# One attention turn in another order: score pairs, full-array scores, products and transposes on TensorE, output extremes on VectorE, weight split on ScalarE

## The chip, the cores and the metric

The kernel runs on the 8 cores of one Trainium2 chip, the same program on each core. The metric is the device time of the slowest core in microseconds (us). Before the change it is 883.55 us, the median of 3 runs (881.64 to 884.59).

A core has five engines that run side by side and meet only at semaphores. TensorE (PE in the profile; its weight loads are PEld) multiplies matrices into the accumulation memory PSUM. VectorE (DVE), ScalarE (ACT) and GpSimd (POOL) work on the results, and SyncE (SP) issues the transfers. Each engine takes its instructions strictly in the order in which they are written, so an instruction that waits holds up everything written behind it on that engine.

## The reference

The program is one encoder layer over 32 images of 256 by 256: an edge filter makes 256 tokens of 256 channels for each image, then attention with fake quantization, a layer norm, a mixture of experts, and a second layer norm. The change lies in the attention.

```python
xq = fake_quant(x, axis=-1)
wq = fake_quant(qkv_w, axis=0)
qkv = xq @ wq.T + qkv_b
...                                  # 16 heads of 16 channels
attn = jnp.einsum('bhnd,bhmd->bhnm', fake_quant(q), fake_quant(k)) * scale
attn = jax.nn.softmax(attn, axis=-1)
out = jnp.einsum('bhnm,bhmd->bhnd', attn, fake_quant(v))
out = out.transpose(0, 2, 1, 3).reshape(B, N, C)
oq = fake_quant(out)                 # one minimum and maximum over all images
return oq @ pw.T + proj_b
```

Because `fake_quant(out)` needs the extremes of the attention's output over all 32 images, every core computes the attention of all 32, and goes on to the experts with its own 4.

## The kernel before

The attention is a loop of 32 turns, one image in each (n in the code). A turn has 16 slots, one for each head of the **next** image: the scores S of image n+1 are made in turn n (LEAD = 16), while the transposed scores ST, the exponentials, the products with V and the output transposes of image n run.

What one head or group costs each engine:

- **Scores and their maxima.** TensorE writes S of one head, 256 by 256, into one of two PSUM tiles (`pS`). VectorE reduces it to the negated row maximum (`reduce`, L1144). A score may start only when the reduce of the score two slots earlier has ended (`S_room`, L926), since only two tiles exist. Heads 0 and 2 of a group of four are made from 32 rows of the array (`S_and_ST`, L990) and share a slot with two heads of transposed scores; heads 1 and 3 are made on the full 128 rows (`S_full`, L946), from a copy of Q that a transfer has placed apart.
- **The maxima go back into Q.** GpSimd splits the maxima of 8 heads into two bf16 parts (`max_parts`, L852 to L861), TensorE transposes them (`Z`, L957), VectorE adds them to Q (`addq`, L1147). From this qT and K TensorE makes the transposed scores.
- **Exponentials and products.** ScalarE turns each pair of transposed scores into probabilities (`exps`, L1081). TensorE multiplies them with V (`PV`, L1004: 4 products on 32 columns of the array each; two PV calls make a group g of four heads). After two groups ScalarE copies the outputs out of PSUM (`evac`, L1090), TensorE transposes them (`R`, L1019), and VectorE takes reciprocals of the denominators (`denominators`), the maximum (`most`) and the minimum (`least`) of 16 columns. The transposes Z and R share the PSUM tile `pM`, so a Z also waits until `least` has read the R before it (L962).
- **Weight split.** From turn 6 to 18 the attention also prepares the experts' weights: ScalarE casts one piece (`hi`, L1111), and GpSimd subtracts it from the original (`lo`, L908). The first piece is the small router; the other 12 are 128 by 1152. On GpSimd the `lo` of turn n stands directly ahead of `max_parts(n + 1, 1)`, which feeds `Z(n + 1, 1)` in slot 4 of the next turn.

The order in each engine's program is written out by hand. On TensorE the list `order` (L1040) maps a slot to its work: an even entry is a score pair with transposed scores, an odd one a full-array score followed by a PV. R stands in slots 0 and 8, Z in slots 4 and 12. On VectorE each slot has its reduce first; `addq` stands in slots 5 and 13, the denominators and `most` in slots 1 and 9, `least` in slots 2 and 10. HEADS (L41) says which head of a group a slot's score belongs to, so that row scores get heads 0 and 2 and full-array ones heads 1 and 3. In turns 0 and 1 a filler matmul (`busy`, L935) stands ahead of each score.

Of the kernel before, what the change touches and what calls it, by code (L numbers as in the profile page):

```python
# [37 lines left out]
DIRECT = [*range(OWN), B - 2, B - 1]  # L38
LATER = [n for n in range(B) if n not in DIRECT]
BATCHES = [LATER[8 * b:8 * b + 8] for b in range(4)]  # L40
HEADS = [2, 1, 0, 3, 2, 0, 1, 3, 2, 1, 0, 3, 2, 1, 0, 3]  # L41


class Chain:
# [50 lines left out]
def build(nc, x, scharr, qkv_w, qkv_b, qkv_b_col, proj_w, proj_b_col, router_t, e_bias, gate_t, up_t, down_t, out):  # L95
# [10 lines left out]
    with ExitStack() as whole:  # L106
# [622 lines left out]
        with ExitStack() as at:  # L729
# [42 lines left out]
            with nc.Block() as block:  # L772
# [139 lines left out]
                def _(pe):  # L912
# [70 lines left out]
                    def ST(n, g, h2):  # L983
                        ST_room(n, g, h2)
                        for kt in range(2):
                            for j in range(2):
                                last = ST_part(n, g, h2, kt, j)
                        last.then_inc(s_st, 1)

                    def S_and_ST(ahead, c, n, g, h2):  # L990

                        S_room(ahead, c)
                        if n < WARM:
                            busy(c)
                        S_half(ahead, c, 0)
                        ST_room(n, g, h2)
                        for j in range(2):
                            ST_part(n, g, h2, 0, j)
                        S_half(ahead, c, 1).then_inc(s_S, 1)
                        for j in range(2):  # L1000
                            last = ST_part(n, g, h2, 1, j)
                        last.then_inc(s_st, 1)
# [34 lines left out]
                    pe.wait_ge(s_rows, 2)  # L1037
                    nc.tensor.transpose(pM[:, 0:6], ext_rows, ident[0:6, 0:6]).then_inc(s_all, 1)
                    keep_clock(nc, 18, pST[0][:, 0, :, :], identb, pint[:, :, :])
                    order = [0, 1, 2, 3, 4, 6, 5] + list(range(7, 16))  # L1040
                    for c in range(LEAD):
                        if c >= 6 and HEADS[c] in Q_only:
                            S_full(0, c)
# [5 lines left out]
                    for n in range(B):  # L1049
                        for slot in range(16):  # L1050
                            ahead, c = n + (slot + LEAD) // 16, (slot + LEAD) % 16
                            k = order[slot]
                            if k % 2 == 0:
                                if ahead < B:
                                    S_and_ST(ahead, c, n, k // 4, k // 2 % 2)
                                else:
                                    ST(n, k // 4, k // 2 % 2)
                            elif ahead < B:
                                S_full(ahead, c)
                            if k % 2 == 1 and k > 3:  # L1060
                                PV(n, k // 4 - 1, k // 2 % 2)
                            elif k % 2 == 1 and n > 0:
                                PV(n - 1, 3, k // 2)
                            elif k % 2 == 1:
                                keep_clock(nc, 2, pO[:, :, :], identb, pint[:, :, :])
                            if slot in (0, 8) and n > 0:
                                R(n - 1, slot // 8)
                            if slot == 4:
                                Z(n, 1)
                            if slot == 12 and n + 1 < B:  # L1070
                                Z(n + 1, 0)
                            if slot == 14 and n == B - 1:
                                R(n, 0)
# [5 lines left out]
                @block.scalar  # L1079
                def _(act):  # L1080
                    def exps(n, g):  # L1081
                        for h2 in range(2):
                            act.wait_ge(s_st, 8 * n + 2 * g + h2 + 1)
                            if 4 * n + g >= 2:

                                act.wait_ge(s_pv, 4 * n + g - 1)
                            nc.scalar.activation(pr_[g % 2][:, 2 * h2:2 * h2 + 2, :, :], pST[h2][:, :, :, :], ACT.Exp,  # L1087
                                                 scale=esc[:, 0:1]).then_inc(s_exp, 1)

                    def evac(n, h):  # L1090
                        act.wait_ge(s_pv, 4 * n + 2 * h + 2)
                        if n > 0:
                            act.wait_ge(s_r, 2 * n + h - 1)
                        nc.scalar.copy(ot[h][:, :, :], pO[:, :, :]).then_inc(s_ot, 1)  # L1094

                    act.wait_ge(s_rnd, 1)
                    nc.scalar.activation(Q[0][:, 0::2, :], raw[0][:, 0:2, :], ACT.Identity, bias=ownm[:, 0:1],
                                         scale=own1[:, 0:1]).then_inc(s_k0, 1)
                    act.wait_ge(s_qsc, 1)
                    for n in range(B):  # L1100
                        exps(n, 0)
                        if n > 0:
                            evac(n - 1, 1)
                        exps(n, 1)
                        exps(n, 2)
                        evac(n, 0)
                        k = n - SPLIT_FROM
                        if 0 <= k < len(pieces):
                            raw_, hi, _, _, cols = pieces[k]
                            act.wait_ge(s_sl, 16 * (k + 1))  # L1110
                            nc.scalar.copy(flat(hi)[:, cols], flat(raw_)[:, cols]).then_inc(s_whi, 1)  # L1111
                        exps(n, 3)
                    evac(B - 1, 1)

                @block.vector
                def _(dve):
# [84 lines left out]
                    for n in range(B):  # L1201
                        for slot in range(16):
                            if n + 1 < B:
                                reduce(n + 1, slot)
                            if n > 0:
                                h = slot // 8
                                if slot in (1, 9):
                                    denominators(n - 1, h)
                                    if n - 1 in DIRECT:
                                        norm(n - 1, h)  # L1210
                                    else:
                                        most(n - 1, h)
                                if slot in (2, 10):
                                    if n - 1 in DIRECT:
                                        minimum(n - 1, h)
                                    else:
                                        least(n - 1, h)
                            if slot == 5:
                                addq(n, 1)
                            if slot == 6:  # L1220
                                for b in range(len(BATCHES)):
                                    if n == BATCHES[b][-1] + 3 or n == B - 1 == BATCHES[b][-1] + 2:
                                        extremes(b)
                            if slot == 13 and n + 1 < B:
                                addq(n + 1, 0)
# [654 lines left out]
```

## Time and profile before

| | |
|---|---|
| median of 3 runs | 883.55 us (881.64 to 884.59) |
| the profiled execution | 882.54 us, span of its slowest core 880.8 us |
| spans of the 8 cores | 874.7 to 880.8 us |
| granted TensorE clock | 0.995 to 0.998 of full speed on all cores |
| PE busy | 830.1 us, 94% of the span |
| DVE busy | 683.7 us, 78% |
| ACT busy | 523.0 us, 59% |
| POOL busy | 429.6 us, 49% |

The profiled execution was taken on the slowest core. Its span goes from the first to the last instruction; the execution's time is 1.7 us longer. Busy matmul time is the time between a matmul's issue and its modelled end, and matmuls overlap, so a busy PE isn't a PE at its peak. The attention's turns lie between 283 and 690 us of the span. A timeline row gives the start of an instruction (or of several like it that follow each other without a gap) in us from the span's start, its length, the engine, the source line, the operation, what it writes and reads, how many there are, and in brackets the idle time of the engine just before it and what ended it.

### The profile page before, as it was taken

The numbers are of one execution on the slowest core, as the hardware profiler recorded it, in microseconds if no ns is written. First come the engines' busy times: TensorE is split into PE (matmuls) and PEld (weight loads), VectorE is DVE, ScalarE is ACT, GpSimd is POOL, SyncE is SP. The second block draws the span as 40 slices with busy tenths as digits, with TensorE's granted clock in tenths as the row PEclk, the third lists the DMA queues.
The fourth block names the chain that finished last, engine by engine and source line by source line (L and its number), as shares of the span: only waits on it lengthen the run. The fifth ranks groups of instructions, "written<-read, shape, count | busy, mean of one in ns | idle before, by whom it ended". The sixth has DMA issues, their size and how long they took to land. (4 is left out here: it accounts for less than half of the span.)

```text
span 880.8 us, 19621 instructions; the slowest of 8 cores (874.7 to 880.8 us)
## 1 busy us (share of the span) xinstructions
PE 830.1 (94%) x7440; PEld 532.2 (60%) x7440; DVE 683.7 (78%) x1476; ACT 523.0 (59%) x685; POOL 429.6 (49%) x592
## 2 busy tenths in 40 slices
PE   5899999999998999999999999999999799999996
PEld 5899999788873333333333333333333368888885
DVE  3787667498998899999999999999998444455334
ACT  3444444698941777778887887777778232242221
POOL 4248322255656454477777765654551133323323
PEclk9999999999999999999999999999999999999998
DMA  7665553188772323432332122212200101211221
GB/s 197 201 207 179 180 180 109 41 302 310 287 269 94 113 85 124 139 111 101 135 112 72 57 85 85 85 47 82 86 13 1 49 6 65 62 38 51 92 65 36
DMA packets 30892, 100.32 MB, mean 114 GB/s; under 512 B 4144, under 2 KB 6320, under 8 KB 30672
## 3 DMA queue, kind: packets, MB, share of 16 engines
q1 hardware_dynamic: 30800, 99.08, 34.3%
q8 instruction: 60, 0.98, 0.5%
q14 instruction: 32, 0.26, 0.1%
HBM read 67.54 MB, written 27.33 MB: 108 GB/s over the span
## 5 line engine op out<-in xcount | busy, mean ns | idle before, releaser
L1144 DVE TENSOR_REDUCE neg_max<-pS 128x2 f32<-128x512 f32 x512 | 334.3, 685 | 17.7 <-PE pS L953 6.2
L1087 ACT ACTIVATE probs<-pST,exp_scale 128x1024 f32<-128x1024 f32 x256 | 279.6, 1118 | 101.8 <-PE pST L980 101.5
L1014 PE MATMUL pO<-probs,V 128*32 128x256 f32 x2048 | 163.2, 391 | 1.1 <-ACT ot L1094 1.1
L932 PE MATMUL pS<-K,Q 32*128 32x256 bf16 x516 | 100.7, 273 | 8.0 <-DVE neg_max L1144 2.0
L953 PE MATMUL pS<-K 128*128 128x256 bf16 x508 | 98.8, 276 | 9.9 <-DVE neg_max L1144 6.5
L1389 POOL TENSOR_TENSOR prod_lo<-raw,prod_hi 128x512 fp32r<-128x512 f32 x36 | 46.7, 1298 | 110.8 <-ACT prod_hi L1458 110.8
L980 PE MATMUL pST<-qT,K 32*128 32x256 bf16 x1024 | 100.1, 272 | 0.0
L932 PEld LDWEIGHTS pS<-K,Q 32*128 32x128 bf16 x516 | 30.1, 92 | 106.0 <-DVE neg_max L1144 64.9
L277 POOL TENSOR_TENSOR gray_lo<-gray,gray_hi 128x516 fp32r<-128x516 f32 x32 | 41.7, 1302 | 82.4 <-ACT gray_hi L316 82.4
L1474 ACT ACTIVATE K<-pG 128x512 f32<-128x512 f32 x36 | 21.5, 597 | 98.5 <-PE pG L1563 98.5
L859 POOL TENSOR_SCALAR neg_max_parts<-neg_max 128x16 bf16<-128x16 f32 x64 | 16.6, 260 | 128.5 <-DVE neg_max L1144 128.5
L400 DVE CUSTOM_DVE_ANT_0 edges_T<-gx 128x256 f32<-128x256 f32 x64 | 43.6, 713 | 42.6 <-ACT gx L309 42.4
L1014 PEld LDWEIGHTS pO<-probs,V 128*32 128x32 f32 x2048 | 40.6, 108 | 55.2 <-issue 52.9
L454 PE MATMUL pc<-band_hi,gray_hi 128*128 128x260 f32 x384 | 59.5, 292 | 13.7 <-ACT gray_hi L316 10.8
L953 PEld LDWEIGHTS pS<-K 128*128 128x128 bf16 x508 | 34.6, 97 | 56.6 <-DVE neg_max L1144 54.6
L1798 DVE TENSOR_TENSOR K<-K,weight_of_expert 128x512 f32<-128x512 f32 x30 | 20.8, 693 | 60.9 <-ACT K L1474 60.8
L818 POOL TENSOR_SCALAR raw<-raw,qkv_inv 128x512 f32<-128x512 f32 x94 | 63.9, 688 | 0.1
L316 ACT CAST gray_hi<-gray 128x516 fp32r<-128x516 f32 x32 | 20.0, 624 | 70.5 <-PE pc L454 50.7
L454 PEld LDWEIGHTS pc<-band_hi,gray_hi 128*128 128x128 f32 x384 | 52.9, 196 | 13.8 <-issue 13.8
L674 POOL TENSOR_TENSOR pair_excess<-qk 128x512 f32<-128x512 f32 x32 | 42.3, 1322 | 38.8 <-DVE qkv_neg_min L648 31.4
L454 PE MATMUL pc<-band_lo,gray_hi 128*128 128x260 f32 x384 | 58.1, 288 | 0.0
L454 PE MATMUL pc<-band_hi,gray_lo 128*128 128x260 f32 x384 | 58.1, 288 | 0.0
(294 smaller groups left out, 1860.4 us busy)
## 6 DMA issues: line engine op xcount, KB each, us to landing
xin<-x SPq DMA_DIRECT2D x32, 768.0 KB, 5.1
raw<-qkv_scratch SPq DMA_DIRECT2D x32, 768.0 KB, 4.5
qkv_scratch<-qk SPq DMA_DIRECT2D x16, 1024.0 KB, 4.8
qkv_scratch<-vt SPq DMA_DIRECT2D x16, 512.0 KB, 5.6
weight_of_expert<-expert_weights_scratch SPq DMA_DIRECT2D x30, 256.0 KB, 3.2
K<-Q SPq DMA_DIRECT2D x64, 64.0 KB, 2.0
gate_raw<-gate_t SPq DMA_DIRECT2D x4, 576.0 KB, 5.4
up_raw<-up_t SPq DMA_DIRECT2D x4, 576.0 KB, 5.4
```

Source lines behind the costliest of these rows:

```text
L277: nc.gpsimd.tensor_tensor(gl[a][:, :, :], gray[a][:, :, :], gh[a][:, :, :].bitcast(F32), ALU.subtract).then_inc(s_gl[a], 1)
L400: nc.vector.tensor_tensor_reduce(hT[:, k, i * CH + a * N:i * CH + a * N + N], gx[m][:, 0, :], gx[m][:, 1, :], 1.0, -BIG, ALU.add, ALU.max, ...
L454: last = nc.tensor.matmul(pc[m][:, :, 126 * t:126 * t + 130], x_[a][:, t, k * P + dx:k * P + dx + P], w_[:, dx, :, 2 - 2 * t:132 - 2 * t], ...
L674: nc.gpsimd.tensor_tensor(o, first, second, ALU.subtract).then_inc(s_dif, 1)
L818: nc.gpsimd.tensor_scalar(raw[r][:, 2 * t:2 * t + 2, :], raw[r][:, 2 * t:2 * t + 2, :], qinv[:, t:t + 1], MAGIC, ALU.mult, ALU.add).then_i ...
L932: return nc.tensor.matmul(pS[c % 2][:, qt, :], Q[r][rows, g, qt * P:qt * P + P], K[r][rows, g, :], start=True, stop=True)
L953: last = nc.tensor.matmul(pS[c % 2][:, qt, :], Q_only[head_of(c)][n % 2][:, c // J, qt * P:qt * P + P], K[n % 3][:, c // J, :], start=True ...
L980: return nc.tensor.matmul(pST[h2][:, j, kt, :], K[r][rows, g, kt * P:kt * P + P], qT[r][rows, g, :], start=True, stop=True)
L1014: last = nc.tensor.matmul(pO[32 * j:32 * j + 32, g % 2, :], V[r][:, kt, 8 * (g // 2) + 2 * j + g % 2, :], pr_[g % 2][:, j, kt, :], start=( ...
L1087: nc.scalar.activation(pr_[g % 2][:, 2 * h2:2 * h2 + 2, :, :], pST[h2][:, :, :, :], ACT.Exp, scale=esc[:, 0:1]).then_inc(s_exp, 1)
L1144: nc.vector.tensor_reduce(nm[n % 2][:, :, h], pS[c % 2][:, :, :], AXX, ALU.max, negate=True).then_inc(s_red, 1)
L1389: nc.gpsimd.tensor_tensor(pl[q % 3][:, :], prod[q % 2][:, :], ph[q % 3][:, :].bitcast(F32), ALU.subtract).then_inc(s_plo, 1)
```

## The change

It changes the order in which the instructions of a turn stand on TensorE, VectorE and ScalarE. No instruction is added or taken away in the steady turns.

```diff
-HEADS = [2, 1, 0, 3, 2, 0, 1, 3, 2, 1, 0, 3, 2, 1, 0, 3]
+HEADS = [2, 0, 1, 3, 1, 2, 0, 3, 2, 1, 0, 3, 2, 1, 0, 3]
+ROW_SLOTS = (0, 1, 5, 6, 8, 10, 12, 14)
+PV_SLOTS = (2, 3, 5, 7, 10, 11, 13, 15)
...
-                    order = [0, 1, 2, 3, 4, 6, 5] + list(range(7, 16))
...
-                            k = order[slot]
-                            if k % 2 == 0:
+                            if slot in ROW_SLOTS:
+                                k = ROW_SLOTS.index(slot)
                                 if ahead < B:
-                                    S_and_ST(ahead, c, n, k // 4, k // 2 % 2)
+                                    S_and_ST(ahead, c, n, k // 2, k % 2)
                                 else:
-                                    ST(n, k // 4, k // 2 % 2)
+                                    ST(n, k // 2, k % 2)
                             elif ahead < B:
                                 S_full(ahead, c)
-                            if k % 2 == 1 and k > 3:
-                                PV(n, k // 4 - 1, k // 2 % 2)
-                            elif k % 2 == 1 and n > 0:
-                                PV(n - 1, 3, k // 2)
-                            elif k % 2 == 1:
-                                keep_clock(nc, 2, pO[:, :, :], identb, pint[:, :, :])
+                            if slot in PV_SLOTS:
+                                k = PV_SLOTS.index(slot)
+                                if k >= 2:
+                                    PV(n, k // 2 - 1, k % 2)
+                                elif n > 0:
+                                    PV(n - 1, 3, k)
+                                else:
+                                    keep_clock(nc, 2, pO[:, :, :], identb, pint[:, :, 0:256])
...
                         evac(n, 0)
+                        exps(n, 3)
                         k = n - SPLIT_FROM
                         if 0 <= k < len(pieces):
                             raw_, hi, _, _, cols = pieces[k]
                             act.wait_ge(s_sl, 16 * (k + 1))
                             nc.scalar.copy(flat(hi)[:, cols], flat(raw_)[:, cols]).then_inc(s_whi, 1)
-                        exps(n, 3)
...
                                 h = slot // 8
-                                if slot in (1, 9):
+                                if slot in (0, 8):
                                     denominators(n - 1, h)
```

With A for a score pair with transposed scores, F for a full-array score, C for a PV, and R and Z for the transposes, the slots of a turn read so:

| slot | 0 | 1 | 2 | 3 | 4 | 5 | 6 | 7 | 8 | 9 | 10 | 11 | 12 | 13 | 14 | 15 |
|---|---|---|---|---|---|---|---|---|---|---|---|---|---|---|---|---|
| before | A R | F C | A | F C | A Z | A | F C | F C | A R | F C | A | F C | A Z | F C | A | F C |
| now | A R | A | F C | F C | F Z | A C | A | F C | A R | F | A C | F C | A Z | F C | A | F C |

The order on three engines, word for word. First TensorE from the last PV of a turn on, before: `pS<-K,Q` with `pST<-qT,K` is a score pair with transposed scores, `pS<-K` a full-array score, `pO<-probs,V` a PV, `pM<-ident,ot` the R.

```order
1339 L1014 MATMUL pO<-probs,V 32x256 x4
1340 L932 MATMUL pS<-K,Q 128x256
1341 L980 MATMUL pST<-qT,K 128x256 x2
1342 L932 MATMUL pS<-K,Q 128x256
1343 L980 MATMUL pST<-qT,K 128x256 x2
1344 L1029 MATMUL pM<-ident,ot 128x128 x4
1345 L953 MATMUL pS<-K 128x256 x2
1346 L1014 MATMUL pO<-probs,V 32x256 x4
1347 L932 MATMUL pS<-K,Q 128x256
1348 L980 MATMUL pST<-qT,K 128x256 x2
1349 L932 MATMUL pS<-K,Q 128x256
1350 L980 MATMUL pST<-qT,K 128x256 x2
```

The same place now:

```order
1340 L1016 MATMUL pO<-probs,V 32x256 x4
1341 L934 MATMUL pS<-K,Q 128x256
1342 L982 MATMUL pST<-qT,K 128x256 x2
1343 L934 MATMUL pS<-K,Q 128x256
1344 L982 MATMUL pST<-qT,K 128x256 x2
1345 L1031 MATMUL pM<-ident,ot 128x128 x4
1346 L934 MATMUL pS<-K,Q 128x256
1347 L982 MATMUL pST<-qT,K 128x256 x2
1348 L934 MATMUL pS<-K,Q 128x256
1349 L982 MATMUL pST<-qT,K 128x256 x2
1350 L955 MATMUL pS<-K 128x256 x2
1351 L1016 MATMUL pO<-probs,V 32x256 x4
```

The second score pair has moved from slot 2 to slot 1, directly behind R, and the full-array scores with the first two PVs follow it.

VectorE from one `addq` (`qT<-pM,Q`) to the next, before: `neg_max<-pS` is the reduce, the RECIPROCAL the denominators, and the two reduces of `pM` are `most` and `least`.

```order
610 L1154 TENSOR_TENSOR qT<-pM,Q 128x512
611 L1144 TENSOR_REDUCE neg_max<-pS 128x2 x4
612 L1165 RECIPROCAL K<-pM 128x16
613 L1183 TENSOR_REDUCE K<-pM 128x16
614 L1144 TENSOR_REDUCE neg_max<-pS 128x2
615 L1186 TENSOR_REDUCE K<-pM 128x16
616 L1144 TENSOR_REDUCE neg_max<-pS 128x2 x3
617 L1154 TENSOR_TENSOR qT<-pM,Q 128x512
```

The same place now:

```order
610 L1157 TENSOR_TENSOR qT<-pM,Q 128x512
611 L1147 TENSOR_REDUCE neg_max<-pS 128x2 x3
612 L1168 RECIPROCAL K<-pM 128x16
613 L1186 TENSOR_REDUCE K<-pM 128x16
614 L1147 TENSOR_REDUCE neg_max<-pS 128x2 x2
615 L1189 TENSOR_REDUCE K<-pM 128x16
616 L1147 TENSOR_REDUCE neg_max<-pS 128x2 x3
617 L1157 TENSOR_TENSOR qT<-pM,Q 128x512
```

The reciprocal and `most` stand one reduce earlier, directly behind the reduce of the slot in which R is made; `least` stays.

ScalarE around the cast of a weight piece (`up_hi<-up_raw`; in the profile's turns `down_hi` and `gate_hi` too), before: `probs` are the exponentials, two of them a group, `ot<-pO` the copies of the outputs.

```order
244 L1094 COPY ot<-pO 128x512
245 L1087 ACTIVATE probs<-pST,exp_scale 128x1024 x4
246 L1094 COPY ot<-pO 128x512
247 L1111 CAST up_hi<-up_raw 128x1152
248 L1087 ACTIVATE probs<-pST,exp_scale 128x1024 x4
249 L1094 COPY ot<-pO 128x512
```

The same place now:

```order
248 L1097 COPY ot<-pO 128x512
249 L1090 ACTIVATE probs<-pST,exp_scale 128x1024 x2
250 L1115 CAST up_hi<-up_raw 128x1152
251 L1090 ACTIVATE probs<-pST,exp_scale 128x1024 x2
252 L1097 COPY ot<-pO 128x512
```

The cast stood between the copy of the first outputs and the last two exponentials of its turn; it now stands behind these two, ahead of the next turn's first exponentials. On GpSimd and SyncE the order is as it was.

## Rows read from the trace of the kernel before

**Rows 1.** The page: busy tenths of TensorE in 40 slices, and the reduces' group

```profile
PE   5899999999998999999999999999999799999996
...
L1144 DVE TENSOR_REDUCE neg_max<-pS 128x2 f32<-128x512 f32 x512 | 334.3, 685 | 17.7 <-PE pS L953 6.2
```

**Rows 2.** Timeline of TensorE: first score of turn 0 and of two turns in a row

```profile
283.39 0.28 PE L932 MATMUL pS<-K,Q 32*128 32x256 bf16 x1
...
411.78 0.26 PE L932 MATMUL pS<-K,Q 32*128 32x256 bf16 x1
...
424.40 0.26 PE L932 MATMUL pS<-K,Q 32*128 32x256 bf16 x1
```

**Rows 3.** The same view inside that turn: R, full-array score, PV, later slots

```profile
412.23 0.66 PE L1029 MATMUL pM<-ident,ot 128*128 128x128 f32 x4
412.72 0.38 PE L953 MATMUL pS<-K 128*128 128x256 bf16 x2
413.03 0.64 PE L1014 MATMUL pO<-probs,V 128*32 128x256 f32 x8
413.60 0.28 PE L932 MATMUL pS<-K,Q 32*128 32x256 bf16 x1
...
416.45 0.39 PE L953 MATMUL pS<-K 128*128 128x256 bf16 x2 [0.20 <-DVE neg_max L1144]
```

**Rows 4.** Timeline of VectorE in the same turn, slots 1 to 5

```profile
413.14 0.69 DVE L1144 TENSOR_REDUCE neg_max<-pS 128x2 f32<-128x512 f32 x1 [0.21 <-PE pS L953]
413.75 0.25 DVE L1165 RECIPROCAL K<-pM 128x16 f32<-128x16 f32 x1
...
414.19 0.68 DVE L1144 TENSOR_REDUCE neg_max<-pS 128x2 f32<-128x512 f32 x1
414.78 0.41 DVE L1186 TENSOR_REDUCE K<-pM 128x16 f32<-128x256 f32 x1
415.11 1.88 DVE L1144 TENSOR_REDUCE neg_max<-pS 128x2 f32<-128x512 f32 x3
416.91 0.41 DVE L1154 TENSOR_TENSOR qT<-pM,Q 128x512 bf16<-128x512 bf16 x1
```

**Rows 5.** Timeline of TensorE in the last turn, which makes no scores

```profile
677.32 0.39 PE L980 MATMUL pST<-qT,K 32*128 32x256 bf16 x4
677.64 0.66 PE L1029 MATMUL pM<-ident,ot 128*128 128x128 f32 x4
678.23 0.64 PE L1014 MATMUL pO<-probs,V 128*32 128x256 f32 x8
678.80 0.39 PE L980 MATMUL pST<-qT,K 32*128 32x256 bf16 x4
679.12 0.64 PE L1014 MATMUL pO<-probs,V 128*32 128x256 f32 x8
...
680.01 0.40 PE L967 MATMUL pM<-identb,neg_max_parts 128*128 128x128 bf16 x4
680.40 0.39 PE L980 MATMUL pST<-qT,K 32*128 32x256 bf16 x4
```

**Rows 6.** Timeline of ScalarE around a weight piece

```profile
408.80 0.58 ACT L1094 COPY ot<-pO 128x512 f32<-128x512 f32 x1
409.26 1.16 ACT L1111 CAST down_hi<-down_raw 128x1152 fp32r<-128x1152 f32 x1
410.31 3.14 ACT L1087 ACTIVATE probs<-pST,exp_scale 128x1024 f32<-128x1024 f32 x3
414.07 1.11 ACT L1087 ACTIVATE probs<-pST,exp_scale 128x1024 f32<-128x1024 f32 x1 [0.62 <-PE pST L980]
```

**Rows 7.** Timeline of GpSimd behind that piece

```profile
410.51 2.64 POOL L908 TENSOR_TENSOR down_lo<-down_raw,down_hi 128x1152 fp32r<-128x1152 f32 x1 [2.62 <-ACT down_hi L1111]
413.12 0.26 POOL L859 TENSOR_SCALAR neg_max_parts<-neg_max 128x16 bf16<-128x16 f32 x1
413.46 0.27 POOL L861 TENSOR_TENSOR neg_max_parts<-neg_max,neg_max_parts 128x16 bf16<-128x16 f32 x1
```

## The prediction

> **What bounds the kernel now.** I read the page first. Its busy tenths [rows 1] show TensorE at 9 through the whole attention, so the reader could think that it's full there. I then read the timeline of TensorE over a few turns. A turn's first score comes at 411.78 and the next turn's at 424.40, so a turn takes 12.62 us [rows 2]; from 283.39, where turn 0 begins, to 677.32, where the last one does [rows 2, 5], 31 turns take 393.9 us, 12.7 each, so nearly all are like this one. Inside the turn TensorE stops though it's busy by the page: the full-array score of slot 6 starts at 416.45 after 0.20 us of waiting for a reduce [rows 3]. The timeline of VectorE shows the other side: at 413.14 a reduce has waited 0.21 us for a score, while between 415.11 and 416.91 three reduces stand back to back [rows 4]. So neither engine is full. With two score tiles between them they wait for each other in turns: VectorE starves where TensorE runs R or a PV, TensorE where VectorE runs the extra `least` and `addq`. What one turn costs is set by how these pieces alternate, and that is what the change moves.
>
> The Trainium skill, Trainium Kernel Development and Optimization (Performance Expectations, "Reading a trace"), says that busy matmul time is a bad measure of how near a kernel is to the limit, because matmuls are pipelined. Taking the 9s at face value, a new order could give nothing in the turns and the sum below would lose its whole gain; by the rule they prove nothing, and the 0.20 us wait agrees with the rule.
>
> **The prices.** A is a score pair with transposed scores, F a full-array score, C a PV. Start to start on TensorE: A to R 0.32, A to C 0.32 (678.80 to 679.12), R to C 0.59, Z to A 0.39 [rows 5]; R to F 0.49, F to C 0.31, C to the next 0.57; slot 0's own A to R 0.45 (411.78 to 412.23) [rows 2, 3]. A to C is new in the steady turns and the last turn has it. R to A and F to A have no row: R to F and R to C bound R to A at 0.49 and 0.59, I take 0.59, a change of shape like R to C. The 0.10 between those two is what a change of shape costs, so F to A is like F to C, 0.32, and F to Z, without such a change, 0.22; between 0.2 and 0.4 for both keeps every end. On VectorE: a reduce may start 0.43 after its score (412.72 to 413.14), the next follows 0.60 later, its end is 0.685 after its start [rows 1, 4], and the waiting score starts 0.06 after that end (the second of the three reduces at 415.11 ends at 416.39, slot 6 starts at 416.45 [rows 3, 4]). Reciprocal and `most` take 0.44 together, `least` 0.33; `addq` is as long as `least` and gets 0.33 [rows 4].
>
> **The walk over a turn.** With these prices and the new order, in us from the first score. TensorE: slot 0 at 0, R 0.45, slot 1 1.04, slot 2 1.36, its PV 1.68. VectorE: reduce 0 at 0.45, the denominators wait for R (0.66 long) until 1.15, reduce 1 at 1.59, ending 2.28. That wait is new, 0.1 us long; behind it stand `most` and all later reduces, and TensorE waits for the reduces. Slot 3 could start at 2.25 and starts at 2.34 behind reduce 1. Then PV 2.66, slot 4 3.23, Z 3.45, slot 5 3.86 (behind reduce 3), PV 4.18, slot 6 4.75, slot 7 5.07, PV 5.39, slot 8 5.99 (behind reduce 6), R 6.31, slot 9 6.80, slot 10 7.19, PV 7.51, slot 11 8.23 (behind reduce 9), PV 8.55, slot 12 9.12, Z 9.44, slot 13 9.76, PV 10.08, slot 14 10.65, slot 15 10.97, PV 11.29, and the next turn's first score 11.89, behind reduce 14. VectorE idles about 0.2 us in all of it: its own work is 16 reduces, two lots of 0.77 and two `addq`, 11.8 us, which is the floor. The same walk over the old order ends 0.13 short of the 12.62 in the rows, so I add 0.1: **12.0 us, 0.62 less per turn**. Bounds: 11.8 by VectorE's floor; at the dear end, if the six new hand-overs cost 0.1 more each, about 12.4.
>
> Where I cost an edit at nothing: the PV of slot 5 needs the copy of the outputs before it. PV 3 starts at 2.66 and is 0.64 long, the copy 0.58 [rows 3, 6], so it's done near 3.9, ahead of 4.18; late, it would cost its lateness. Exponentials run earlier or at the same distance from their users. The new HEADS order puts head 1 two slots earlier in the start before turn 0 and swaps one filler, and turn 0's fillers read the same 512 columns as before: at most one slot of 0.6 us either way.
>
> **The weight split.** It's moved on one engine and felt on another. Before, the cast starts at 409.26, 10.10 us into its turn (which begins at 411.78 − 12.62 = 399.16), and is 1.16 long; GpSimd's `lo` starts at 410.51 and `max_parts` directly behind it, at 413.12, with its second part at 413.46 for 0.27 [rows 6, 7]. It's done at 413.73, and Z of slot 4 comes 1.5 us later at about 415.3, so the `lo` is hidden. Now the cast stands behind the last exponential. That one starts 0.47 after slot 14's transposed scores (413.60 to 414.07 shows this distance), ScalarE is free for the cast 1.02 later (three exponentials take 3.14, one 1.11), the cast takes 1.16, `lo` follows 0.09 later and holds GpSimd 2.61, `max_parts` takes 0.34 and 0.27, and Z could start some 0.08 after it [rows 3, 6, 7]: 6.04 from slot 14 to the next turn's Z. Slot 14 stands at 10.65, so Z comes at 16.69, which is 4.7 into the next turn; its place is 3.45. **Z waits 1.2 us.** Behind it on TensorE stand slot 5's pair, the PV and every later score; VectorE's reduce 5 waits for them, and behind it `addq`, so nothing fills the gap. Behind `max_parts` on GpSimd stand the next K, Q and V, which are needed a turn later, so they cost nothing; likewise the next turn's first exponential starts 0.7 us late and its PV is far off. SyncE's transfers that wait for Q and V start about 3 us later and have most of a turn left.
>
> A slow turn is then the loop from Z to slot 14 and back: with VectorE caught up, from Z slot 5 0.39, slot 8 2.49, slot 10 3.70, slot 11 4.74, slot 12 5.63, slot 13 6.27, slot 14 7.16; plus 6.04 gives **13.2 us, 0.58 more than before**. The code has 12 pieces of full size (the router's is small), so 12 slow turns, 8 to 19. The cover that is lost is GpSimd's 1.5 us of slack.
>
> **The sum.** Turns 2 to 30 are 29: 17 x −0.62 = −10.5, 12 x +0.58 = +7.0. In turns 0 and 1 a filler stands ahead of each score and TensorE is closer to full: −0.1 each. In the last turn the copy of the outputs can start some 0.4 us earlier: −0.4. In all −4.1 us. The profiled execution's 882.5 (span 880.8 and 1.7 around it) becomes 878.4; the median of the runs, 883.55, stands 1.0 above that execution, so I forecast 879.4 for the runs.
>
> **Rivals.** First, the new order gains less in a normal turn, because TensorE takes over as the bound: with 12.2 to 12.3 instead of 12.0 the 17 turns give −5.4 to −7.1 and the sum is −1 to +1: about 883.5. For it: TensorE's own path in the new order is 11.4 to 11.5, close to VectorE's 11.8, and two hand-overs have no row. Against it: A to C, the one used twice, has a row at 0.32.
>
> Second, on the other side, the chain through GpSimd is longer than 6.04. Its place is the stretch from the last exponential to Z. No row shows Z following GpSimd closely, spans on GpSimd are rough, and `lo` now runs beside other work. It decides from 0.35 us on (12 x 0.93 = 11.2, the whole gain). With 0.9 more the slow turns take 14.1, 12 x 1.48 = +17.8 against −11.1: 890. Against it: other engines follow each other by 0.06 to 0.09 in these rows, and `lo` ran 2.64 beside reduces already.
>
> Third, the stall doesn't show, because something I haven't seen gives GpSimd its input earlier: then all 29 turns gain, −18.6: 865. The program order speaks against it; only the time of the cast could.
>
> **The numbers.** My forecast of 879, with its own range of 874 to 882, has 0.55; little gain (883.5) 0.23; the longer chain (890) 0.14; no stall (865) 0.08. The range of 869 to 888 leaves out most of the last and the dear half of the second. For this kernel 0.3% (2.7 us) is about what runs can tell from no change: faster than 880.9 takes most of my forecast's chance and the case without a stall, 0.60; within 0.3% 0.26; slower 0.14.
>
> **What will show it.** First scores of two turns 12.0 apart in turns 21 to 30 would bear out the walk, and a wait of a score of slot 3 and 11 for reduces of about 0.1 its details. In turns 8 to 19 first scores 13.2 apart, TensorE waiting about 1.2 us at Z for `max_parts`, and `max_parts` directly behind `lo` would bear out the split. Equal lengths of all turns would prove the second half wrong; a normal turn above 12.3 the first.

## The result, and the profile after

| | before | after |
|---|---|---|
| median of 11 runs each | 884.31 us | 881.62 us |
| ratio, with its 95% interval | | 0.9971 (0.9959 to 0.9984) |
| the profiled execution, span of its slowest core | 882.54, 880.8 us | 881.46, 879.7 us |
| a normal turn (5 to 7, 21 to 29 without 22 and 27) | 12.62 us | 12.02 us |
| a turn with a weight piece (8 to 19 without 14) | 12.62 us | 13.14 us |
| first to last `addq` of the attention | 398.4 us | 395.6 us |

The change gains 2.7 us of 884. It's the difference of two larger sums: most turns are 0.60 shorter, and twelve are 0.52 longer. The 883.55 of the section on the time before was the median of the first 3 of these 11 runs. A median here and in the table of the experiments is over all executions of a kernel, while a ratio leaves out those in which one die ran at a lower granted clock; one execution of the kernel before at 896.18 us, with 0.96 to 0.98 on all cores of the chip of the first four experiments, is still in their ratios and widens the intervals. The lengths of turns in this and later tables go from the `addq` in slot 13 of the turn before to the one in the turn's own slot 13.

In the code the attention's lines have moved down by two or three: `reduce` is now L1147, `addq` L1157, the full-array score L955, the score pair L934, PV L1016, Z L969, R L1031, the cast L1115, `lo` L910. The page after, busy tenths of TensorE in 40 slices and the group of the reduces (busy time and mean, then the idle time before them and what ended it):

```profile
PE   4899999999998999998988989999999899999996
...
L1147 DVE TENSOR_REDUCE neg_max<-pS 128x2 f32<-128x512 f32 x512 | 327.6, 682 | 18.9 <-PE pS L934 16.1
```

Beside [rows 1] nearly nothing has changed: the 9s stand where they stood, with four more 8s, between 396 and 528 us, where the slow turns lie, and the reduces are as long as before. The turns have to be looked at one by one. TensorE in a normal turn after, timeline (start, length, engine, line, operation, out<-in, and in brackets the idle time before it), from the first score of one turn to that of the next; rows that the text doesn't use are left out:

```profile
603.94 0.26 PE L934 MATMUL pS<-K,Q 32*128 32x256 bf16 x1
...
604.39 0.66 PE L1031 MATMUL pM<-ident,ot 128*128 128x128 f32 x4
604.98 0.28 PE L934 MATMUL pS<-K,Q 32*128 32x256 bf16 x1
...
605.30 0.39 PE L955 MATMUL pS<-K 128*128 128x256 bf16 x2
605.62 0.64 PE L1016 MATMUL pO<-probs,V 128*32 128x256 f32 x8
606.26 0.39 PE L955 MATMUL pS<-K 128*128 128x256 bf16 x2
...
607.39 0.39 PE L969 MATMUL pM<-identb,neg_max_parts 128*128 128x128 bf16 x4
607.79 0.28 PE L934 MATMUL pS<-K,Q 32*128 32x256 bf16 x1
...
612.22 0.39 PE L955 MATMUL pS<-K 128*128 128x256 bf16 x2
...
615.96 0.26 PE L934 MATMUL pS<-K,Q 32*128 32x256 bf16 x1
```

615.96 − 603.94 is 12.02, where [rows 2] have 12.62. The R to A that no row of before showed is 604.39 to 604.98, 0.59. VectorE in the same turn:

```profile
603.11 1.98 DVE L1147 TENSOR_REDUCE neg_max<-pS 128x2 f32<-128x512 f32 x3
605.08 0.26 DVE L1168 RECIPROCAL K<-pM 128x16 f32<-128x16 f32 x1
605.25 0.36 DVE L1186 TENSOR_REDUCE K<-pM 128x16 f32<-128x256 f32 x1
605.53 1.27 DVE L1147 TENSOR_REDUCE neg_max<-pS 128x2 f32<-128x512 f32 x2
606.72 0.41 DVE L1189 TENSOR_REDUCE K<-pM 128x16 f32<-128x256 f32 x1
607.05 1.88 DVE L1147 TENSOR_REDUCE neg_max<-pS 128x2 f32<-128x512 f32 x3
608.85 0.41 DVE L1157 TENSOR_TENSOR qT<-pM,Q 128x512 bf16<-128x512 bf16 x1
```

No row shows a wait of 0.1 us or more: the 0.21 us of [rows 4] are gone, and each row starts where the one before ends (a length holds some overlap with the next). Start to start, short waits remain: the three reduces from 603.11 to 605.08 take 1.97, those from 607.05 to 608.85, which wait for nothing, 1.80. So VectorE waits 0.17 us there, for the score of slot 0 and for R, and another 0.05 behind slot 8. The windows of 590 to 610 us, where no weight piece is left, put a number on it. Columns: the stretch, its length, the busy time of PE, PEld, DVE, ACT and POOL with instruction counts, granted clock, DMA share, GB/s. First before, then after:

```profile
590.00:610.00 20.00, 19.00 (x233) 7.16 (x232) 19.05 (x40) 14.83 (x16) 12.39 (x23) 1.00 0.25 66
```

```profile
590.00:610.00 20.00, 19.79 (x242) 7.74 (x242) 19.99 (x41) 16.15 (x17) 11.31 (x20) 1.00 0.17 53
```

By these lengths VectorE idles 0.95 of 20 us before and TensorE 1.00; after, VectorE 0.01 and TensorE 0.21. Both are close to full, so the windows don't tell which of them bounds the turn; the last two experiments do.

A turn with a weight piece shows the other half. TensorE in turn 12 after, from its first score, then GpSimd and ScalarE over the same stretch:

```profile
437.60 0.26 PE L934 MATMUL pS<-K,Q 32*128 32x256 bf16 x1
...
440.82 0.39 PE L955 MATMUL pS<-K 128*128 128x256 bf16 x2
442.26 0.40 PE L969 MATMUL pM<-identb,neg_max_parts 128*128 128x128 bf16 x4 [1.05 <-POOL neg_max_parts L863]
442.59 0.28 PE L934 MATMUL pS<-K,Q 32*128 32x256 bf16 x1
...
450.74 0.26 PE L934 MATMUL pS<-K,Q 32*128 32x256 bf16 x1
```

```profile
438.98 2.64 POOL L910 TENSOR_TENSOR up_lo<-up_raw,up_hi 128x1152 fp32r<-128x1152 f32 x1 [3.82 <-ACT up_hi L1115]
441.60 0.26 POOL L861 TENSOR_SCALAR neg_max_parts<-neg_max 128x16 bf16<-128x16 f32 x1
441.94 0.27 POOL L863 TENSOR_TENSOR neg_max_parts<-neg_max,neg_max_parts 128x16 bf16<-128x16 f32 x1
```

```profile
436.75 1.11 ACT L1090 ACTIVATE probs<-pST,exp_scale 128x1024 f32<-128x1024 f32 x1 [0.26 <-PE pST L982]
437.76 1.14 ACT L1115 CAST up_hi<-up_raw 128x1152 fp32r<-128x1152 f32 x1
```

The cast stands behind the last exponential, `lo` directly behind the cast, `max_parts` directly behind `lo` as in [rows 7], but now Z waits for it, 1.05 us. Z comes 442.26 − 437.60 = 4.66 us into the turn instead of the normal turn's 607.39 − 603.94 = 3.45. VectorE can't fill the gap:

```profile
443.01 0.69 DVE L1147 TENSOR_REDUCE neg_max<-pS 128x2 f32<-128x512 f32 x1 [1.02 <-PE pS L934]
```

### The profile page after: what moved, and what is told of

The parts are those of the page before. It is cut to its first block and busy times, and to the rows that moved or that the text cites. A ratio compares the mean times of both kernels' runs of the same rounds, so it can differ in the third digit from the quotient of the medians.

```text
span 879.7 us, 19622 instructions; the slowest of 8 cores (871.3 to 879.7 us)
## 1 busy us (share of the span) xinstructions
PE 828.1 (94%) x7441; PEld 534.3 (61%) x7441; DVE 681.9 (78%) x1476; ACT 531.1 (60%) x685; POOL 429.6 (49%) x592
## 5 line engine op out<-in xcount | busy, mean ns | idle before, releaser
L1147 DVE TENSOR_REDUCE neg_max<-pS 128x2 f32<-128x512 f32 x512 | 327.6, 682 | 18.9 <-PE pS L934 16.1
L1016 PE MATMUL pO<-probs,V 128*32 128x256 f32 x2048 | 163.0, 391 | 0.9 <-ACT ot L1097 0.9
L955 PE MATMUL pS<-K 128*128 128x256 bf16 x506 | 98.7, 277 | 5.0 <-DVE neg_max L1147 2.1
L934 PE MATMUL pS<-K,Q 32*128 32x256 bf16 x518 | 101.2, 273 | 1.8 <-DVE neg_max L1147 0.6
L934 PEld LDWEIGHTS pS<-K,Q 32*128 32x128 bf16 x518 | 32.3, 92 | 83.1 <-DVE neg_max L1147 53.1
L1016 PEld LDWEIGHTS pO<-probs,V 128*32 128x32 f32 x2048 | 40.6, 108 | 55.2 <-issue 48.8
L955 PEld LDWEIGHTS pS<-K 128*128 128x128 bf16 x506 | 32.0, 97 | 69.2 <-DVE neg_max L1147 65.4
```

Source lines behind the costliest of these rows:

```text
L934: return nc.tensor.matmul(pS[c % 2][:, qt, :], Q[r][rows, g, qt * P:qt * P + P], K[r][rows, g, :], start=True, stop=True)
L955: last = nc.tensor.matmul(pS[c % 2][:, qt, :], Q_only[head_of(c)][n % 2][:, c // J, qt * P:qt * P + P], K[n % 3][:, c // J, :], start=True ...
L1016: last = nc.tensor.matmul(pO[32 * j:32 * j + 32, g % 2, :], V[r][:, kt, 8 * (g // 2) + 2 * j + g % 2, :], pr_[g % 2][:, j, kt, :], start=( ...
L1147: nc.vector.tensor_reduce(nm[n % 2][:, :, h], pS[c % 2][:, :, :], AXX, ALU.max, negate=True).then_inc(s_red, 1)
```

## The experiments

The theory is the prediction's: the TensorE order and VectorE's denominators shorten every turn, and the cast, put behind the last exponential, makes Z late through GpSimd's queue in twelve turns. Rivals: the late cast hurts through ScalarE itself, not through GpSimd; and of the parts of the order, one alone brings the gain. Nine kernels take these apart. Each ratio is against the kernel before on the same chip.

| run | normal turn | turns 8 to 19 | median, us | ratio (95%) |
|---|---|---|---|---|
| after | 12.02 | 13.14 | 881.62 | 0.9971 (0.9959 to 0.9984) |
| new order, cast in its old place | 12.02 | 12.02 | 867.21 | 0.9771 (0.9688 to 0.9855) |
| before, cast moved alone | 12.62 | 13.35 | 893.99 | 1.0086 (1.0052 to 1.0121) |
| after, `lo` one turn later | 12.02 | 12.02 | 869.76 | 0.9793 (0.9723 to 0.9862) |
| before, denominators moved alone | 12.33 | 12.33 | 877.26 | 0.9888 (0.9804 to 0.9972) |
| TensorE's order alone | 12.56 | 12.56 | 882.44 | 0.9986 (0.9974 to 0.9998) |
| denominators and product slots | 12.02 | 12.02 | 867.79 | 0.9825 (0.9807 to 0.9842) |
| denominators and row slots | 12.45 | 12.45 | 876.73 | 0.9937 (0.9918 to 0.9956) |
| before, more work for VectorE | 12.82 | 12.82 | 890.13 | 1.0078 (1.0062 to 1.0094) |
| new order, old cast, more work for VectorE | 12.60 | 12.60 | 885.88 | 1.0018 (1.0002 to 1.0034) |

### The cast

**The changed kernel with the cast back in its place.**

```diff
                         evac(n, 0)
-                        exps(n, 3)
                         k = n - SPLIT_FROM
...
                             nc.scalar.copy(flat(hi)[:, cols], flat(raw_)[:, cols]).then_inc(s_whi, 1)
+                        exps(n, 3)
```

> The new order on TensorE and VectorE with the weight cast back ahead of the last two exponentials. My theory (the cast's late place delays max_parts on GpSimd and so Z): all turns 12.0 us, none at 13.1, Z of slot 4 without a wait; 12 x 1.1 = 13 us less than the changed kernel, about 868 us. Rival (the 13.1 us turns are made by something else that the weight pieces do, such as GpSimd's subtraction running beside VectorE, wherever the cast stands): turns 8 to 19 stay near 13.1, about 881 us.

Turns 8 to 19 are as long as the others. The median is 14.4 us below the changed kernel's 881.62, on another chip; 12 x 1.12 = 13.4 of it is the twelve turns. GpSimd and Z in this kernel:

```profile
431.70 2.63 POOL L910 TENSOR_TENSOR up_lo<-up_raw,up_hi 128x1152 fp32r<-128x1152 f32 x1 [2.52 <-ACT up_hi L1114]
434.31 0.26 POOL L861 TENSOR_SCALAR neg_max_parts<-neg_max 128x16 bf16<-128x16 f32 x1
434.65 0.27 POOL L863 TENSOR_TENSOR neg_max_parts<-neg_max,neg_max_parts 128x16 bf16<-128x16 f32 x1
```

```profile
436.14 0.39 PE L969 MATMUL pM<-identb,neg_max_parts 128*128 128x128 bf16 x4
```

`max_parts` still stands directly behind `lo`, but ends at 434.92, and Z starts 1.2 us later without a wait. The late cast uses up this 1.2 and makes Z wait 1.05 more.

**The kernel before with the cast moved alone.**

```diff
                         evac(n, 0)
+                        exps(n, 3)
                         k = n - SPLIT_FROM
...
-                        exps(n, 3)
```

> The kernel before with the weight cast alone moved behind the last two exponentials. My theory: twelve turns of about 13.3 instead of 12.6 us, 12 x 0.7 = +8 us, about 892 us, with a wait of about 0.7 us at Z for max_parts. Rival (the late cast only hurts together with the new order): no change, 884 us.

The twelve turns take 13.35, 0.73 more each; the kernel is slower. The same wait at Z, in the old order, is longer than the 0.7 that was expected; the turn pays 0.73 of the 1.13 and makes up the rest elsewhere:

```profile
434.15 0.40 PE L967 MATMUL pM<-identb,neg_max_parts 128*128 128x128 bf16 x4 [1.13 <-POOL neg_max_parts L861]
```

**The changed kernel, cast late, with `lo` taken a turn later.** The cast keeps its new place; GpSimd takes each piece a turn after it was cast, when it needs to wait for nothing.

```diff
-                        k = n - SPLIT_FROM
+                        k = n - SPLIT_FROM - 1
                         if 0 <= k < len(pieces):
                             raw_, hi, lo, _, cols = pieces[k]
                             pool.wait_ge(s_whi, k + 1)
```

> The changed kernel with the cast where the change put it, but GpSimd's subtraction of each weight piece a turn later, behind two more max_parts. My theory (GpSimd's queue is what carries the delay): all turns 12.0 us, about 868 us. Rival (ScalarE's queue carries it: the cast stands ahead of the next turn's exponentials and starts them 0.7 us late): turns 8 to 19 stay at 13.1, about 881 us.

```profile
431.33 2.64 POOL L910 TENSOR_TENSOR gate_lo<-gate_raw,gate_hi 128x1152 fp32r<-128x1152 f32 x1
...
435.40 0.26 POOL L861 TENSOR_SCALAR neg_max_parts<-neg_max 128x16 bf16<-128x16 f32 x1 [1.43 <-DVE neg_max L1147]
```

These rows of GpSimd show `lo` done 1.4 us before the maxima that `max_parts` needs, and the twelve turns are 12.02 again though the cast is as late as in the changed kernel. So the cost goes by GpSimd's queue, as predicted; on ScalarE itself the late cast costs the turn nothing.

### The order

**The denominators alone.** The kernel before with `denominators` in slots 0 and 8:

```diff
-                                if slot in (1, 9):
+                                if slot in (0, 8):
                                     denominators(n - 1, h)
```

> The kernel before with VectorE's denominators and output maxima alone one slot earlier. My theory (the turn is set by how VectorE's and TensorE's pieces alternate, so part of the gain is VectorE's): about 12.3 us a turn, -0.3 x 29 = -9 us, about 875 us. Rival (the gain is TensorE's order alone): 12.6 us a turn, 884 us. Second rival (the early denominators wait for R and cost): above 12.6.

**TensorE's order alone.** The new order with the cast in its old place, and the denominators back:

```diff
-                                if slot in (0, 8):
+                                if slot in (1, 9):
                                     denominators(n - 1, h)
```

> TensorE's new order alone: VectorE's denominators back in slots 1 and 9, the weight cast back in its old place. My theory (the gain is shared: the walk with these places gives 12.44 us a turn, because VectorE starves in slot 1 behind R again): about -0.18 x 29 = -5 us against the kernel before, about 879 us. Rival (TensorE's order is the whole gain and the denominators' move nothing): 12.0 us a turn, about 868 us.

A normal turn falls by 0.29 with the denominators alone and by 0.06 with TensorE's order alone, but by 0.60 with both. The first alone brings half of the gain, the second a tenth. VectorE shows why TensorE's order needs the other: in its run alone, rows of VectorE read

```profile
602.58 0.69 DVE L1147 TENSOR_REDUCE neg_max<-pS 128x2 f32<-128x512 f32 x1 [0.31 <-PE pS L934]
603.19 0.25 DVE L1168 RECIPROCAL K<-pM 128x16 f32<-128x16 f32 x1
...
608.75 0.69 DVE L1147 TENSOR_REDUCE neg_max<-pS 128x2 f32<-128x512 f32 x1 [0.20 <-PE pS L955]
```

The reduce of slot 1 waits for a score that R has delayed, and the denominators, which need only R, stand behind that reduce instead of in its wait.

**The products and the denominators, without the rows.** The new order with the cast in its old place, but the row slots and the head of a turn as before:

```diff
-HEADS = [2, 0, 1, 3, 1, 2, 0, 3, 2, 1, 0, 3, 2, 1, 0, 3]
-ROW_SLOTS = (0, 1, 5, 6, 8, 10, 12, 14)
+HEADS = [2, 1, 0, 3, 2, 0, 1, 3, 2, 1, 0, 3, 2, 1, 0, 3]
+ROW_SLOTS = (0, 2, 4, 5, 8, 10, 12, 14)
```

> Row scores and heads in the old slots, the products in the new ones, the denominators early, the weight cast in its old place. My theory (what counts on TensorE is that no full-array score with a PV stands where VectorE has nothing left, so the products' slots carry TensorE's part, and the walk gives 12.0 us): about 867 us, as with the new row slots. Rival (the pairing of the row scores in slots 0 and 1 and 5 and 6 carries it): 12.3 us a turn as with the denominators alone, about 877 us.

**The rows and the denominators, without the products.** The new order with the cast in its old place, but the PVs in their old slots:

```diff
-PV_SLOTS = (2, 3, 5, 7, 10, 11, 13, 15)
+PV_SLOTS = (1, 3, 6, 7, 9, 11, 13, 15)
```

> The new order with the cast in its old place (e1), and the products alone back in their old slots 1, 3, 6, 7, 9, 11, 13, 15; the row slots, the head of a turn and the denominators stay as the change has them. If the product slots carry TensorE's part of the gain, as the run with the old row slots suggests, a normal turn falls back to between e4's 12.33 us (denominators alone) and the 12.62 of before: about 12.4 us, some 878 us in all. If it is the pairing of rows with full-array scores that carries it, the turn stays at 12.02 and the time at e1's 867. Both theories have turns 8 to 19 no longer than the others, since the cast stands in its old place.

With the products in their new slots the turn is 12.02 whichever slots the rows have; with the products in their old ones it's 12.45, which is no better than the denominators alone (12.33). TensorE's part of the gain is in the product slots. The new row slots and HEADS are worth nothing that shows in a normal turn. VectorE's rows with the products in their old slots show what these cost:

```profile
598.62 1.46 DVE L1147 TENSOR_REDUCE neg_max<-pS 128x2 f32<-128x512 f32 x2
600.00 0.41 DVE L1189 TENSOR_REDUCE K<-pM 128x16 f32<-128x256 f32 x1
...
602.45 2.12 DVE L1147 TENSOR_REDUCE neg_max<-pS 128x2 f32<-128x512 f32 x3
604.49 0.25 DVE L1168 RECIPROCAL K<-pM 128x16 f32<-128x16 f32 x1
```

The two reduces of slots 1 and 2 take 1.38 (598.62 to 600.00), where two take 1.20 when nothing is waited for; a PV stands between their scores. The three up to that of slot 8, whose score stands behind the PVs of slots 6 and 7, take 2.04 (602.45 to 604.49) instead of 1.80. With the products in the new slots the same two places take 1.19 (605.53 to 606.72) and 1.85 (609.18 to 611.03).

### Who bounds the new order

**More work for VectorE.** Two reduces of 256 elements, whose results nobody uses, in slot 6 of every turn, in the kernel before and in the new order with the cast in its old place. The edit is the same in both (the tile `extra_max` for the results is left out here):

```diff
                             if slot == 6:
+                                for e in range(2):
+                                    nc.vector.reduce_max(idle[:, 4 * n + 2 * e:4 * n + 2 * e + 2], ident[:, :].unsqueeze(1).broadcast_to([P, 2, P]), AXX)
```

> The kernel before with two more reduces of 256 elements on VectorE in slot 6 of every turn, whose result nobody uses. My theory (before the change VectorE has idle time behind slot 6, in slots 8 and 9, that takes most of it in): a turn grows by about 0.2 us for some 0.6 us of added work, +6 us, about 890 us. Rival (VectorE was the bound already): +0.6 us a turn, +18 us, about 902 us.

> The new order with the weight cast in its old place, and the same two more reduces on VectorE in slot 6 of every turn. My theory (in the new order VectorE is never idle for long, so it's the bound): a turn grows by the whole added work, about 0.6 us, +18 us, about 885 us. Rival (TensorE is the bound of the new order, or both still wait for each other): +0.2 us a turn, about 873 us.

The pair takes 0.66 of VectorE's time in the kernel before (600.77 to 601.43):

```profile
600.77 0.73 DVE L1223 TENSOR_REDUCE extra_max<-ident 128x2 f32<-128x256 f32 x2
601.43 1.87 DVE L1145 TENSOR_REDUCE neg_max<-pS 128x2 f32<-128x512 f32 x3
```

There a turn grows by 0.20, in the new order by 0.58, nearly the whole pair. So the old order has slack for two thirds of it, and the new one for almost nothing: VectorE's work sets the length of a turn there. In that run VectorE has no idle time by its lengths and TensorE 0.55 of 20 us:

```profile
590.00:610.00 20.00, 19.45 (x239) 7.63 (x236) 20.00 (x42) 15.56 (x17) 10.87 (x20) 1.00 0.16 47
```

No run adds work to TensorE, so how much slack TensorE has in the new order isn't shown.

The new order with the cast in its old place (867.21 us) is faster than both kernels. So is the run with the denominators and the product slots (867.79 us on another chip), and the two can't be told apart: their normal turns are equal. Only a part of this gain is in the change as it was made.

## Why the prediction came out

The forecast was 879.4 with −4.1 us; measured are 881.62 and −2.7, on the side that was forecast, by the mechanism that was forecast, and short by a third of the gain. Of the 2.2 us between 879.4 and 881.62, 0.8 is the median before, which rose from 883.55 to 884.31 with more runs, and 1.4 the gain. The forecast's own range of 874 to 882 holds 881.62, near its upper end. Of the prediction's three outcomes it's "within 0.3%", which had 0.26, and not "faster than 880.9", which had 0.60. Term by term:

| term | forecast | measured | what it was |
|---|---|---|---|
| 17 normal turns | −10.5 | −9.35 | 0.60 each, but turns 22 and 30 −0.22, turn 27 −0.45 |
| 12 slow turns | +7.0 | +6.6 | 0.52 each, but turn 14 +0.90 |
| turns 0 and 1 | −0.2 | +0.35 | turn 0 +0.38, turn 1 −0.03 |
| the last turn | −0.4 | −0.47 | from slot 13 before it to its own `addq` |
| sum | −4.1 | −2.9 | the profiled executions |

That the slow turns came out 0.06 cheaper each than forecast is luck; it makes up 0.7 us of what other terms lost. The measured terms come from the turns of the two profiles. The span falls by 1.1 alone: the first `addq` stands 1.8 later after the change (283.8, before 282.0). Nearly all of that comes from 18 filler matmuls ahead of the first score, which the change doesn't touch. TensorE before, then after (core 4, the slowest), then the window of 266 to 270 us there (length, busy time, granted clock, DMA share, GB/s):

```profile
266.86 4.06 PE L69 MATMUL pST<-proj_int_T,identb 128*128 128x512 bf16 x18
```

```profile
266.88 5.75 PE L71 MATMUL pST<-proj_int_T,identb 128*128 128x512 bf16 x18
```

```profile
266.00:270.00 4.00, 3.81 (x13) 0.67 0.00 0
```

They start at the same time and take 1.69 longer, as the granted clock is at half, 1.2 GHz, for a part of them. TensorE had idled 1.58 us shortly before, but it had before the change too, and there the clock stayed full. In the changed kernel's profile core 0 shows the same fall: it idled 1.58 us, its fillers start at 261.26, and its granted clock is 0.50 from 262 to 265 us. Core 6 idled 1.59 us, and the clock stayed at 1.00 through its fillers. What decides between them stays open.

**The walk held.** Slot by slot from the first score, forecast and measured: slot 3 at 2.34 and 2.32, Z at 3.45 and 3.45, slot 5 at 3.86 and 3.85, slot 11 at 8.23 and 8.28, the next turn at 11.89 and 12.02. The 0.1 that was added because the walk over the old order had ended short covers that last 0.13, but the prediction gave no cause for it. Two prices make it up. In slot 8 A to R takes 0.43 (609.91 to 610.34), as in slot 0, and not 0.32, which makes slot 11 0.05 late. And the next turn's first score starts 0.15 after its reduce has ended (615.81 to 615.96) and not 0.06; before, it did so too (424.25 to 424.40). What holds this score isn't known. Both prices without a row came out as taken: R to A 0.59, F to A 0.32 (610.83 to 611.15). The expected waits in slots 3 and 11 are there: slot 3's score starts 0.64 after its PV (605.62 to 606.26), where a PV without a wait takes 0.57.

**The stall held**: Z at 4.66 for 4.7, `max_parts` directly behind `lo`. Slow turns are 13.14 instead of 13.2 because the chain from slot 14 to the next Z takes 5.98 (436.28 to 442.26) and not 6.04, by a few hundredths at its hand-overs; from Z to slot 14 it's 7.15 (442.26 to 449.41) for 7.16. The rival in which TensorE becomes the bound, with normal turns of 12.2 to 12.3, fell with the 12.02, the longer chain with Z at 4.66, the missing stall with the 1.05 us wait. That the floor is VectorE's own work, 11.8, is borne out as well: the 12.02 less the short waits of 0.17 and 0.05 is 11.8.

**One term was missing from the sum, and one had the wrong sign.** Turns 14, 22 and 30 hold `extremes`, two small reduces on VectorE in slot 6, which the prediction leaves out. Here they are after, in turn 22:

```profile
572.54 0.68 DVE L1147 TENSOR_REDUCE neg_max<-pS 128x2 f32<-128x512 f32 x1
573.14 0.41 DVE L1196 TENSOR_REDUCE attn_max<-K 128x1 f32<-128x256 f32 x1
573.47 0.41 DVE L1198 TENSOR_REDUCE attn_min<-K 128x1 f32<-128x256 f32 x1
573.79 1.28 DVE L1147 TENSOR_REDUCE neg_max<-pS 128x2 f32<-128x512 f32 x2
```

They take 0.65 (573.14 to 573.79). Before, such a turn was 0.20 longer than its neighbours; now it's 0.58 longer, as VectorE has no idle time left to hold them. The walk had put VectorE's idle time at 0.2 of 12.0, so that the loss could have been read from it: three times 0.38 is 1.1 us. The runs with more work on VectorE show the same two numbers, 0.20 and 0.58, in every turn.

Turn 0 was costed at −0.1 and costs 0.38. There each score has a filler ahead of it and there is no R in slot 8. Before, TensorE has no wait of 0.1 us or more in the second half of this turn, so it is the bound there and what it loses is lost. In the new order slots 8 and 9 hold two scores without a PV between or beside them; TensorE runs ahead, and the filler before slot 10's score waits:

```profile
292.67 0.31 PE L71 MATMUL pS<-proj_int_T,identb 128*128 128x320 bf16 x1 [0.32 <-DVE neg_max L1147]
```

Then PVs stand in slots 10 and 11, one behind the other, and VectorE waits for scores as it did before:

```profile
294.37 0.69 DVE L1147 TENSOR_REDUCE neg_max<-pS 128x2 f32<-128x512 f32 x1 [0.34 <-PE pS L955]
295.50 1.39 DVE L1147 TENSOR_REDUCE neg_max<-pS 128x2 f32<-128x512 f32 x2 [0.44 <-PE pS L934]
```

The wait is 0.32 of the 0.38. The runs place it: turn 0 takes 12.67 with the products in their old slots and the rest new, 13.21 with the products new and the rows old, 12.99 with both new, 12.62 with the old TensorE order. So it's the product slots. The 0.15 of turn 27 arises inside its first score pair, whose halves start 0.29 apart (627.97 to 628.26) and in another turn 0.13 (615.96 to 616.09); its cause stays open.

The expectation of one run missed by more than any of this: TensorE's order alone was put at 12.44 and took 12.56. Which price of that walk was short isn't shown.

The Trainium skill, Trainium Kernel Development and Optimization (Performance Expectations, "Reading a trace"), holds that busy matmul time is a bad measure of closeness to the limit. The runs agree: at the same 9s in [rows 1] a normal turn gave up 0.60 of 12.62 us, and TensorE's busy time in the steady window even rose, from 19.00 to 19.79 of 20, while VectorE's work set the length of the turn.

## What to carry to other kernels

Where two engines hand a pair of buffers to and fro, walk both programs together from start to start and look for a piece of work that can stand in the other's wait; one part of such a change alone may bring almost nothing (TensorE's order 0.06 of 0.60 us here). When a step is moved on one engine, follow its result into the queue of the next engine and see what stands behind it there: a cast that cost ScalarE nothing took 13 us by holding up a short instruction behind a long one. Once an engine's idle time is gone, list every turn in which it has extra work, since each now costs nearly its full length (0.58 of 0.66 us here).

## What was new about the hardware

- A Z that has stood waiting hands over to the next score pair faster, 0.33 us (442.26 to 442.59), than one that follows a full-array score directly, 0.40 (607.39 to 607.79).
- The lower granted clock (0.67 over 4 us on core 4, 0.50 over 3 us on core 0), in a stretch that the change doesn't touch, moved core 4's attention by 1.7 us, six tenths of what the whole change gains. One profile's span can't tell changes of this size apart; its turns can.
- GpSimd's `lo` was steady: 2.63 to 2.65 us for each of the 12 pieces in all eleven profiles, though its place in the turn differs.
